# Attention kernel on eight cores: one wait and signal per group of scores, even runs of half-row matmuls, reordered end of the first phase

## The edit

Scores: TensorE waits once per group and only the last matmul of a group signals; ScalarE counts groups. Value halves have no wait of their own any more; the wait ahead of the group's scores covers them. TensorE's program counts the half-row matmuls since the last side work and, where the number is odd, puts one value half ahead of the next side work. At the end of phase A the last two rotations come after the maxima; the last V spill is issued at the start of phase B.

```diff
@@ -357,9 +357,9 @@
                 else:
                     pool.tensor_tensor(qbsq[:, :], qbpre[:, :], qbpre[:, :], ALU.mult
                                        ).then_inc(a_qsq, 1)
-                if kind == "QB" or (kind == "K" and kt % 4 == 3 and kt < KT - 1):
-
-                    g = kt // 4 if kind == "K" else KT // 4 - 1
+                if kind == "K" and kt % 4 == 3 and kt < KT - 1:
+
+                    g = kt // 4
                     pool.wait_ge(a_vfree, 16 * (g + 1))
                     for b in range(2):
                         pool.dma_start(out=v_sp[2 + b, :, :, g * 520:(g + 1) * 520],
@@ -562,8 +562,6 @@
 
             kt = KT - 1
             v_evict(kt, 0)
-            rotate()
-            n += 1
             v_evict(kt, 1)
             dve.wait_ge(a_nfull, 4)
             dve.reduce_max(nrm_sb[:, 3:4], psa_n[0:32, :], axis=AX.X)
@@ -572,6 +570,8 @@
             v_evict(kt, 2)
             dve.wait_ge(a_nfull, 5)
             dve.reduce_max(nrm_sb[:, 4:5], psa_n[0:32, :], axis=AX.X).then_inc(a_nfree, 1)
+            rotate()
+            n += 1
             rotate()
             v_evict(kt, 3)
             dve.wait_ge(a_nfull, 6)
@@ -783,6 +783,12 @@
                 pool.dma_start(out=xb[x_buf(n)][:, :], in_=x_t_d[x_tile(n), :, :]
                                ).then_inc(b_xin0[x_buf(n)], 16)
 
+
+            g = KT // 4 - 1
+            for b in range(2):
+                pool.dma_start(out=v_sp[2 + b, :, :, g * 520:(g + 1) * 520],
+                               in_=vsa[g % 2].rearrange("p (b c m) -> p b c m", b=2, c=4)
+                               [:, b, :, :]).then_inc(a_vsp[g % 2], 16)
             for b in range(2):
                 pool.memset(vsb5[b][:, :, :, :, 64:65], 1.0).then_inc(b_ones, 1)
 
@@ -885,33 +891,27 @@
                 hp, seg, w = u // UPH, u // KC, u % KC
                 qt, h = (seg // 2) % NQT, seg % 2
                 row, bank = (u % 2) * 64, u % 5
-                if u >= 5:
-
-                    pe.wait_ge(b_exp, GROUP_OF[u - 5] + 1)
-                pe.matmul(ps_s[:, bank * 512:(bank + 1) * 512],
-                          kd[hp % 2][h][row:row + 64, (w // 2) * 128:(w // 2 + 1) * 128],
-                          qd[hp % 2][h][row:row + 64, qt * 512:(qt + 1) * 512],
-                          start=True, stop=True).then_inc(b_qk, 1)
-
-            def values(u, last):
+                return pe.matmul(ps_s[:, bank * 512:(bank + 1) * 512],
+                                 kd[hp % 2][h][row:row + 64, (w // 2) * 128:(w // 2 + 1) * 128],
+                                 qd[hp % 2][h][row:row + 64, qt * 512:(qt + 1) * 512],
+                                 start=True, stop=True)
+
+            def value_half(u, half):
+
                 hp, seg, w = u // UPH, u // KC, u % KC
                 h, sl = seg % 2, u % 15
                 c = 4 * (w // 4) + (w // 2) % 2 + 2 * (w % 2)
-                pe.wait_ge(b_exp, GROUP_OF[u] + 1)
                 if w == 0:
                     if seg > 0:
                         pe.wait_ge(b_ctxT, seg)
                     if u % UPH == 0 and hp >= 2:
                         pe.wait_ge(b_vin[hp % 2], 16 * (hp // 2))
-
-                for half in (1 - last, last):
-                    r = pe.matmul((ps_x, ps_y)[half][0:65, :],
-                                  v4[half * 64:half * 64 + 64, hp % 2, v_at(c),
-                                     h * 65:h * 65 + 65],
-                                  pt_sb[half * 64:half * 64 + 64, sl * 512:(sl + 1) * 512],
-                                  start=(w == 0), stop=(w == KC - 1))
-                    if w == KC - 1:
-                        r.then_inc(b_ctx, 1)
+                r = pe.matmul((ps_x, ps_y)[half][0:65, :],
+                              v4[half * 64:half * 64 + 64, hp % 2, v_at(c), h * 65:h * 65 + 65],
+                              pt_sb[half * 64:half * 64 + 64, sl * 512:(sl + 1) * 512],
+                              start=(w == 0), stop=(w == KC - 1))
+                if w == KC - 1:
+                    r.then_inc(b_ctx, 1)
 
             juse = 0
 
@@ -998,11 +998,24 @@
                 return r
 
             pe.wait_ge(a_wv1, 16)
+            halves = 0
             for g, (u, k) in enumerate(GROUPS):
 
+                if u + k > 5:
+
+                    pe.wait_ge(b_exp, GROUP_OF[u + k - 6] + 1)
                 for m in range(u, u + k):
-                    scores(m)
+                    r = scores(m)
+                    halves += 1
+                r.then_inc(b_qk, 1)
+
+                last = (u + k - 1) % 2
+                due = [(v, half) for v in VALUES[g] for half in (1 - last, last)]
                 if slot_of(g) is not None and slot_of(g)[1] in PLAN[u // UPH]:
+                    if due and halves % 2 == 1:
+
+                        value_half(*due.pop(0))
+                    halves = 0
                     hp, t = slot_of(g)
                     kind, i, part, parts = PLAN[hp][t]
                     if part == 0:
@@ -1022,10 +1035,13 @@
                     if part == parts - 1:
                         r.then_inc(b_jfull, 1)
                         juse += 1
-                for v in VALUES[g]:
-                    values(v, (u + k - 1) % 2)
+                for v, half in due:
+                    value_half(v, half)
+                    halves += 1
+            pe.wait_ge(b_exp, len(GROUPS))
             for v in VALUES[len(GROUPS)]:
-                values(v, (NU - 1) % 2)
+                for half in range(2):
+                    value_half(v, half)
             take_j()
             ctx_transposes(NSEG - 1).then_inc(b_jfull, 1)
 
@@ -1037,7 +1053,7 @@
                     act.wait_ge(b_mhat, hp)
 
 
-                act.wait_ge(b_qk, u + k)
+                act.wait_ge(b_qk, g + 1)
                 act.activation(pt_sb[:, (u % 15) * 512:(u % 15 + k) * 512],
                                ps_s[:, (u % 5) * 512:(u % 5 + k) * 512], AF.Exp,
                                bias=mhat_sb[:, hp:hp + 1], scale=0.125).then_inc(b_exp, 1)
```

## The program it belongs to

```python
def _L0_attn_ref(hidden_states, Wq, bq, Wk, bk, Wv, bv):      # 16 heads of 64, S = 8192, D = 1024, B = 2
    q = hidden_states @ Wq + bq ; k = hidden_states @ Wk + bk ; v = hidden_states @ Wv + bv
    ...
    q = q * cos_pos + _rotate_half_interleaved(q) * sin_pos
    k = k * cos_pos + _rotate_half_interleaved(k) * sin_pos
    scores = jnp.einsum('bhqd,bhkd->bhqk', q, k) / jnp.sqrt(jnp.asarray(HD, hidden_states.dtype))
    probs = jax.nn.softmax(scores, axis=-1)
    ctx = jnp.einsum('bhqk,bhkd->bhqd', probs, v)
    ...
def _reference_tuple_inner(x, W_r, W_k, W_v, mu_r, mu_k):
    ...
    r = jax.nn.sigmoid(jnp.einsum('btc,dc->btd', xr, W_r))
    k = jnp.einsum('btc,dc->btd', xk, W_k)
    k_act = jnp.square(jax.nn.relu(k))
    out = r * jnp.einsum('btc,dc->btd', k_act, W_v)
    ...
x = _layernorm(x + attention(x)) ; x = _layernorm(x + ffn(x))
```

## Baseline

| what | us |
|---|---|
| median of 3 runs | 2760.03 (2752.28 to 2762.32) |
| profiled execution, its own time | 2753.88 |
| its span (core 1, the slowest) | 2752.1 |
| PE matmuls busy | 2443.5 (89%) |
| ACT busy | 2267.3 (82%) |
| exponentials of phase B (L1041), busy | 2057.7, 1643 of them |
| idle of ACT just before them | 170.9, of which 167.6 released by scores (L891) |
| idle of PE before scores (L891) | 144.2, of which 135.9 released by the exponentials |

### Profiler output for the unedited kernel

One profiled execution on the slowest core, in us unless ns is written; L12 is line 12 of the kernel. 1 busy time (PEld: TensorE's weight loads), 2 busy tenths in 40 slices (PEclk: granted clock), 3 DMA queues, 4 the chain that ended last, 5 costly groups with the idle time before them and its releaser, 6 DMA issues. The chain is left out here.

```text
span 2752.1 us, 53149 instructions; the slowest of 8 cores (2739.8 to 2752.1 us)
## 1 busy us (share of the span) xinstructions
PE 2443.5 (89%) x17032; PEld 1132.1 (41%) x17032; DVE 983.4 (36%) x2279; ACT 2267.3 (82%) x1964; POOL 406.0 (15%) x402
## 2 busy tenths in 40 slices
PE   5989999999999999999999989998999888855777
PEld 2333433443344434443444444444444444432333
DVE  3653343333334333433333324332433100015553
ACT  3338988998999899988999999999999999963444
POOL 1111111100110011100111111010101000015553
PEclk9999999999999999999999999999999999977899
DMA  7966277323332232223332342324232200031211
GB/s 202 274 193 167 54 162 199 99 71 108 108 89 85 94 108 78 70 78 119 109 93 101 119 81 93 117 103 81 93 116 89 35 5 5 5 97 65 92 62 62
DMA packets 78779, 274.04 MB, mean 100 GB/s; under 512 B 24516, under 2 KB 26820, under 8 KB 57670
## 3 DMA queue, kind: packets, MB, share of 16 engines
q1 hardware_dynamic: 48246, 223.26, 24.1%
q0 software_dynamic: 30288, 47.39, 9.6%
HBM read 250.50 MB, written 46.34 MB: 108 GB/s over the span
## 5 line engine op out<-in xcount | busy, mean ns | idle before, releaser
L1041 ACT ACTIVATE pt_sb<-ps_s,mhat_sb 128x1024 bf16<-128x1024 f32 (+1 forms) x1643 | 2057.7, 1325 | 170.9 <-PE ps_s L891 167.6
L908 PE MATMUL ps_y<-pt_sb,v_sb 64*65 64x512 bf16 x4096 | 1154.3, 380 | 5.0 <-DVE ctxT L1062 4.9
L908 PE MATMUL ps_x<-pt_sb,v_sb 64*65 64x512 bf16 x4096 | 1154.1, 380 | 4.1 <-DVE ctxT L1062 3.1
L891 PE MATMUL ps_s<-qd,kd 64*128 64x512 bf16 x4096 | 943.9, 376 | 144.2 <-ACT pt_sb L1041 135.9
L891 PEld LDWEIGHTS ps_s<-qd,kd 64*128 64x128 bf16 x4096 | 337.7, 94 | 535.0 <-issue 332.7
L908 PEld LDWEIGHTS ps_x<-pt_sb,v_sb 64*65 64x65 bf16 x4096 | 396.1, 106 | 207.1 <-issue 103.4
L908 PEld LDWEIGHTS ps_y<-pt_sb,v_sb 64*65 64x65 bf16 x4096 | 396.1, 106 | 196.4 <-issue 99.9
L847 POOL TENSOR_TENSOR ksq<-kpre 128x512 bf16<-128x512 bf16 x112 | 115.6, 1037 | 1276.6 <-PE ps_j L961 695.2
L1084 DVE TENSOR_SCALAR kpre<-ps_j,bk_sb 128x512 bf16<-128x512 f32 x112 | 84.0, 750 | 512.9 <-PE ps_j L934 512.9
L934 PE MATMUL ps_j<-xb,wk_sb 128*128 128x512 bf16 x896 | 233.8, 384 | 2.5 <-DMA xb<-xT_spill 1.3
L1060 DVE COPY ctxT<-ps_x 65x512 f32<-65x512 f32 x64 | 43.9, 687 | 374.8 <-PE ps_x L908 244.0
(11 more groups left out here) (145 smaller groups left out, 1590.1 us busy)
## 6 DMA issues: line engine op xcount, KB each, us to landing
xb<-xT_spill SPq DMA_DIRECT2D x96, 1024.0 KB, 6.0
xf<-x_t SPq DMA_DIRECT2D x32, 1024.0 KB, 11.1
cs_sb<-cs SPq DMA_DIRECT2D x128, 256.0 KB, 3.0
xT_spill<-xb SPq DMA_DIRECT2D x16, 1024.0 KB, 10.3
xb<-x_t POOLq DMA_DIRECT2D x13, 1024.0 KB, 12.3
v_sb<-v_spill SPq DMA_DIRECT2D x6, 2080.0 KB, 10.4
v_spill<-vsb POOLq DMA_DIRECT2D x16, 520.0 KB, 6.1
ctx_spill<-ctxn POOLq DMA_DIRECT2D x32, 256.0 KB, 2.9
```

The source lines that it names most:

```text
L891: pe.matmul(ps_s[:, bank * 512:(bank + 1) * 512], kd[hp % 2][h][row:row + 64, (w // 2) * 128:(w // 2 + 1) * 128], qd[hp % 2][h][row:row + ...
L908: r = pe.matmul((ps_x, ps_y)[half][0:65, :], v4[half * 64:half * 64 + 64, hp % 2, v_at(c), h * 65:h * 65 + 65], pt_sb[half * 64:half * 64 ...
L1041: act.activation(pt_sb[:, (u % 15) * 512:(u % 15 + k) * 512], ps_s[:, (u % 5) * 512:(u % 5 + k) * 512], AF.Exp, bias=mhat_sb[:, hp:hp + 1] ...
```

## A guess before measuring

In the attention phase ScalarE and TensorE were taken as almost level, TensorE setting the pace at neighbouring projections. Savings of 35, 10 and 2 us made 47 us, giving 2,713 us, range 2,693 to 2,742 us.

## On the chip

New time over old: 0.984, so faster.

The changed kernel takes 2713.21 us (median of 4 runs, 2712.39 to 2713.79). Its ratio to the kernel before is 0.984, with a 95% interval of 0.9823 to 0.9858. The profiled execution took 2713.03 us, its slowest core (core 3) 2711.4 us.

What follows compares the result with a forecast made beforehand.

Steps and rivals of the forecast that it cites:

- even numbers of half-row matmuls between pieces of side work: Attention phase, between side work: 15 half-row matmuls take eight steps, 14 and 16 seven and eight, saving 0.11 us per slot.
- 45 us for the even runs: Attention phase: even runs save 35 us in the first four passes and 10 us in passes five to seven.
- rival: Attention phase: saved steps become score-bank waits, moved value halves delay projections; nothing won, about 2,762 us; within 0.5%: chance 0.12.
- one wait and one signal per group are no gain by themselves: Attention phase: no gain, since matmuls inside a run start without a gap and the last score decides as before.
- The phase boundary: First phase's end: the V spill's two issues, 1.47 us, leave the way to the barrier, maxima come earlier; 2 us.

## Review

### Why the total was right and its terms were not

The kernel was forecast at 2,713 us and measured 2713.2 us. The direction and the main mechanism were right; the exact hit is luck: one term was forecast some 15 us too high and two together some 15 us too low.

**Main cause: even numbers of half-row matmuls between pieces of side work.** The forecast said that the fifteenth of a run takes a step of 0.22 us alone, and that runs of 14 and 16 save 0.11 us per slot. The trace shows it: slots of 2.82 and 2.60 us in turn, where all took 2.81 us. Taking the even runs out of the changed kernel costs 30.5 us (2743.7 against 2713.2 us), 24.6 of them in the attention phase; putting them alone into the kernel before shortens that phase by 22.7 us (2234.0 to 2211.3) and the whole by 16.5 us in two executions. Moving a value half ahead of all side work, so that neighbouring runs stay odd, gives no gain (ratio 1.0004). So the even number counts, and not the value half's new place. The Trainium skill, "TensorEngine Tiling (Array Packing)", section "Key Properties", says that different tiles run matmuls in parallel; the trace agrees, as two halves start 0.00 to 0.01 us apart. That a lone half pays a whole step is what the 2.81 us showed.

**The mis-sized term: 45 us for the even runs.** The forecast took all but a few of TensorE's saved steps as saved time, because TensorE at 2.70 us per slot is still behind ScalarE at 2.54. Counted from the plan, the change removes 253 steps (6,352 to 6,099 up to the last piece of side work), 176 of them in the first four passes; at 0.216 us that is 54.6 us, more than the 45 forecast. The attention phase (phase B) gave back 24.6 us in one comparison and 22.7 us in the other, less than half. Where the rest went shows when the changed kernel is compared, piece by piece of side work, with the same kernel without even runs (means of six cores, 26.3 us in all). The 145 slots of neighbouring projections that lost a step became 30.5 us shorter, 0.21 us each: a whole step, as the forecast said of slots in which TensorE is behind. 97 other stretches that lost a step became 15.7 us shorter. The loss stands in 13 places where the moved value half is the first of a new sum over keys and has to wait for VectorE's copy of the sum before it, now ahead of the side work: 12 of these slots became 1.0 to 1.8 us longer, 16.8 us in all, of which the slots behind them gave 5.4 back, steps saved there included. A version that moves a half ahead of all side work has 25 such places and lost 26.5 us in them and the slots behind. So the forecast put at nothing a delay of the side work that it had named in its rival, and that cost 11.4 us net. A kernel that leaves just these halves in their place was not run. The remaining 8.5 us lie in 323 stretches whose number of steps did not change, and were not traced.

**The step that failed: "one wait and one signal per group are no gain by themselves".** It was read from a stretch in which TensorE is behind and its matmuls start without a gap, and there it holds: with this part alone the 299 slots of neighbouring projections became 0.8 us shorter in all. But the kernel took 0.9961 of the time before (0.9944 to 0.9979), about 11 us less, and the attention phase was 12.0 us shorter, 7.7 of them in the 141 stretches of more than 16 half-row matmuls between side work. That is where TensorE waits: in the kernel before, 131 of its 136 us of waiting for the exponentials stood in these stretches and 0.2 us in the 299 slots. In the slots where TensorE waits for ScalarE, the values come 0.14 us sooner behind the first score, and ScalarE's wait for scores fell by 12.5 us. The Trainium skill, "TensorE: Matmul & The Clock Gate", section "The cost: per-tile semaphore tail", gives 26.3 ns for each signal of a packed tile and calls a single signal on the last safe for correctness. By that figure 2,453 signals fewer (4,096 less 1,643 groups) would be an estimated 65 us if all stood on the path; the run shows 12 us for waits and signals together. It does not part the two. That waits alone cost is shown by the even runs with 4,096 waits more: an attention phase 39.5 us longer than without them.

**The phase boundary: 2 us forecast, 5.5 us measured.** The forecast took only the 1.47 us of the spill's issue off the way. But the transfers themselves took 5.4 and 6.6 us to land on the slowest core, and the next phase waited for that: on each of the eight cores of the kernel before its first scores start 1.05 to 1.06 us after the second transfer has landed. With the spill alone moved, the time from the copy of the maximum (mhat) to the first scores fell from 4.9 to 7.5 us to 0.6 to 0.8 us, and the kernel took 0.998 of the time (0.9968 to 0.9991). The new order of the maxima brought nothing: from the last K projection to the copy of the maximum (mhat) it took 16.9 us on every core, against 15.4 us at the median before.

**The sum as measured:** the versions form a chain. The kernel before took 2760.0 us, with one wait and signal per group 2750.1, with the new end of the first phase besides 2743.7, and with the even runs 2713.2 us: 9.9, 6.4 and 30.5 us of the 46.8. The attention phase alone went from 2234.0 to 2222.0, 2219.4 and 2194.8 us. Some 3 us of the 30.5 lie ahead of the attention phase, where nothing differs, so the even runs are worth 25 us rather than 30. Each part put alone into the kernel before gave 11, 5.5 and 16.5 us, 33 in all; the parts do not simply add up in the slowest core's time.

**The rival,** that the saved steps all turn into waits for score banks, was wrong as a whole. TensorE's waits for score banks hardly rose (149.8 us idle before scores without even runs, 151.3 with them, on the slowest cores). But its second half came true in part: a value half ahead of side work did delay the side work, for 11 us net.

### What to carry to other kernels

Where half-array matmuls run in pairs, count them between two pieces of full-array work: an odd number wastes a step each time, worth 0.21 us in slots that TensorE fills. Move across the border only a matmul that waits for nobody: here 13 of the moved ones had to wait for another engine, held up the side work behind them and cost 11 us net. Count such places before pricing the saving: here less than half of the saved time of TensorE reached the end. Look for waits and signals that another already covers in slots that start behind a stall, not in those that run saturated, and let no transfer be issued just ahead of a barrier that must wait for its landing.

### What the runs showed of the hardware that was not expected

- Waits in TensorE's stream are not free even when they are already satisfied: a wait on each value half instead of each unit, 4,096 more, lengthened phase B by 39.5 us, 9.6 ns each on average. They cost where TensorE starts behind a stall (33.3 us in 141 long stretches) and hardly where it is saturated (2.7 us in 299 slots). Partners then start 0.12 to 0.15 us apart behind a stall, with one wait per unit 0.09 us, with one per group 0.02 us.
- In this program the end of a phase waits until the last DMA has landed and not only until it was issued: with two transfers issued last, the first scores of phase B start 1.05 to 1.06 us after the second has landed, on all eight cores (4.9 to 7.5 us after mhat); with no transfer issued just ahead, 0.6 to 0.8 us after mhat.
